# One core per sequence of a fused attention and spectral layer: row buffers at the end, output-weight lead, order at the head's end, complete running sums

## What was changed

Four edits. (1) The last 52 row tiles instead of the last 24 use the 24 large buffers in the dead part of `xnt`, in turn; each buffer has its own semaphores, and rows are loaded 20 ahead of the one being stored instead of 4 there. (2) An output job may start only when the jobs that release the load of the output weights ended more than 10 steps ago. (3) The last turns of the head have another order of key, score and value work. (4) From group 16 on the running sum takes all 16 steps, so the Z job multiplies one part instead of three (4 matmuls instead of 12) and is charged 2.5 slots instead of 5, and VectorE adds two more steps in each group.

```diff
@@ -20,8 +20,9 @@
 LN64 = float(np.log(64.0))
 SLOTS_A_PHASE = 6.7
 SLOTS_FIRST = 7.4
-ADDED = 14
+FEW_ADDED = 14
 NBIG = 24
+BIG_FROM = 124
 Z_SLOTS = 5.0
 OVERDRAW = 2.7
 ONE_PASS = 2
@@ -36,6 +37,10 @@
 
 def pair_of(g):
     return g // 8
+
+
+def added(g):
+    return FEW_ADDED if g < 16 else NST
 
 
 def d1_kinds(cp):
@@ -133,7 +138,7 @@
                 return chore_at.get(("W", kind[1], 9), s) < s - 3
             if kind[0][0] == "O":
                 need = [("Q", 56), ("Q", 57), ("V", 3, 15), ("K", 7, 1), ("F", 15)]
-                return all(ended_at.get(k, s) < s for k in need)
+                return all(ended_at.get(k, s) < s - 10 for k in need)
             if kind[0] == "Q" and kind[1] in EARLY_Q:
                 return ended_at.get(("V", 3, 15), s) < s
             return True
@@ -187,7 +192,7 @@
                 mine.append(c)
             if s >= NST and d == 2:
                 assert now is None
-                credit -= Z_SLOTS
+                credit -= Z_SLOTS if g <= 16 else 2.5
                 self.z_at[s] = self._begin(("Z", g - 1))
                 self._end(self.z_at[s])
             elif s >= NST and (s % 2 == 0 or now is None and p == 7 and not first
@@ -322,9 +327,14 @@
     def kbuf(p):
         return KB[:, (p % 2) * 4096:(p % 2 + 1) * 4096]
 
+    def row_at(n):
+        if n < BIG_FROM:
+            return n % NXH, n // NXH
+        return NXH + (n - BIG_FROM) % NBIG, (n - BIG_FROM) // NBIG
+
     def row_buf(n):
-        if n >= NROW - NBIG:
-            i = n - (NROW - NBIG)
+        i = row_at(n)[0] - NXH
+        if i >= 0:
             at = (i // 3) * 2048 + 512 + (i % 3) * 512
             return XNT.bitcast(F32)[:, at:at + 512]
         return xh(n)
@@ -385,10 +395,8 @@
         s_wq = [sem(f"wq_in{i}") for i in range(2)]
         s_wv = sem("wv_in")
         s_wo = sem("wo_in")
-        s_hl = [sem(f"half_in{i}") for i in range(NXH)]
-        s_hs = [sem(f"half_out{i}") for i in range(NXH)]
-        s_bl = sem("last_rows_in")
-        s_bs = sem("last_rows_out")
+        s_hl = [sem(f"half_in{i}") for i in range(NXH + NBIG)]
+        s_hs = [sem(f"half_out{i}") for i in range(NXH + NBIG)]
         s_ms = sem("memsets")
         s_st = sem("stats")
         s_rs = sem("rstd")
@@ -428,7 +436,7 @@
         def adds_at(s):
 
             g, d = divmod(s, NST)
-            return g * (ADDED - 1) + min(max(d, 1), ADDED - 1)
+            return sum(added(i) - 1 for i in range(g)) + min(max(d, 1), added(g) - 1)
 
 
         @blk.tensor
@@ -556,9 +564,9 @@
                 g = jobs[j][1]
                 b = pf[plan.bank[j]]
                 wait_consumed(te, plan.before[j])
-                te.wait_ge(s_add, (ADDED - 1) * (g + 1))
+                te.wait_ge(s_add, adds_at(NST * g + NST - 1))
                 te.wait_ge(s_ex, 2 * NST * (g + 1))
-                parts = [psb(g)] + [pbuf(NST * g + d) for d in range(ADDED, NST)]
+                parts = [psb(g)] + [pbuf(NST * g + d) for d in range(added(g), NST)]
                 last = 2 * len(parts) - 1
                 for n in range(2 * len(parts)):
                     e = parts[n // 2][:, (n % 2) * 1024:(n % 2 + 1) * 1024]
@@ -580,16 +588,15 @@
                     filler(j, i)
 
             te.wait_ge(s_id, 16)
-            for t in range(NTT + 5):
-                if t < NTT:
-                    transposes(t)
+            for t in range(NTT):
+                transposes(t)
                 if t == 4:
                     te.wait_ge(s_con, 3 * 16)
                     te.wait_ge(s_bz, 2 * 16)
-                if 8 <= t < NTT + 4 and t % 2 == 0:
+                if t >= 8 and t % 2 == 0:
                     values(t - 8)
                     values(t - 7)
-                if 4 <= t < NTT + 4:
+                if t >= 4:
                     if t % 4 == 0:
                         te.wait_ge(s_xt, t)
                     for j in plan.head[t - 4]:
@@ -597,6 +604,23 @@
                             filler(j, i)
                 if t >= 5:
                     scores(t - 5)
+            te.wait_ge(s_xt, NTT)
+            k7, va, vb = (plan.head[NTT - 4 + i][0] for i in range(3))
+            for i in range(8):
+                filler(k7, i)
+            scores(27)
+            values(24)
+            values(25)
+            scores(28)
+            for i in range(16):
+                filler(va, i)
+            scores(29)
+            values(26)
+            values(27)
+            scores(30)
+            for i in range(16):
+                filler(vb, i)
+            scores(31)
             for s in range(NST, NSTEP):
                 step(s)
             now, at = plan.open_at_end
@@ -650,7 +674,7 @@
                 s = u // 2
                 if u % 2 == 0 and s >= NP:
                     sc.wait_ge(s_pv, s - NP + 1)
-                    if (s - NP) % NST < ADDED:
+                    if (s - NP) % NST < added((s - NP) // NST):
                         sc.wait_ge(s_add, adds_at(s - NP))
                     else:
                         sc.wait_ge(s_z, (s - NP) // NST + 1)
@@ -722,10 +746,8 @@
                     op = v.tensor_scalar_mul(dst, b.rearrange("p (r k) -> p r k", r=2), 1.0 / D)
                 else:
                     n = plan.row_of[kind]
-                    if n < NROW - NBIG:
-                        v.wait_ge(s_hl[n % NXH], (n // NXH + 1) * 16)
-                    else:
-                        v.wait_ge(s_bl, NBIG * 16)
+                    b_at, use = row_at(n)
+                    v.wait_ge(s_hl[b_at], (use + 1) * 16)
                     op = v.tensor_tensor(row_buf(n), b, row_buf(n), ALU.add)
                 op.then_inc(s_con2, 1)
 
@@ -809,7 +831,7 @@
                     if g >= 2:
                         v.wait_ge(s_z, g - 1)
                     v.tensor_tensor(psb(g), pbuf(s - 1), pbuf(s), ALU.add).then_inc(s_add, 1)
-                elif 1 < d < ADDED:
+                elif 1 < d < added(g):
                     v.wait_ge(s_ex, 2 * s + 2)
                     v.wait_ge(s_add, adds_at(s) - 1)
                     v.tensor_tensor(psb(g), psb(g), pbuf(s), ALU.add).then_inc(s_add, 1)
@@ -884,33 +906,30 @@
 
             def load(n):
                 kind, r = plan.rows[n]
-                if n >= NXH:
-                    sp.wait_ge(s_hs[n % NXH], (n // NXH) * 16)
-                sp.dma_start(out=xh(n), in_=tile(x_d, r) if kind == "F" else part_d[r]
-                             ).then_inc(s_hl[n % NXH], 16)
-
-            sp.wait_ge(s_fil, plan.fil_ord[plan.where[("D1", 3, 7)]] + 1)
-            for n in range(AHEAD):
-                load(n)
-            def load_big(n):
-                if n == NROW - NBIG:
+                b_at, use = row_at(n)
+                if n == BIG_FROM:
                     sp.wait_ge(s_fil, max(plan.fil_ord[plan.where[k]] + 1
                                           for k in (("Q", 63), ("K", 7, 7), ("F", 63))))
-                r = plan.rows[n][1]
-                sp.dma_start(out=row_buf(n), in_=part_d[r]).then_inc(s_bl, 16)
-
+                if use:
+                    sp.wait_ge(s_hs[b_at], use * 16)
+                sp.dma_start(out=row_buf(n), in_=tile(x_d, r) if kind == "F" else part_d[r]
+                             ).then_inc(s_hl[b_at], 16)
+
+            sp.wait_ge(s_fil, plan.fil_ord[plan.where[("D1", 3, 7)]] + 1)
+            loaded = 0
             for n in range(NROW):
-                if n + AHEAD < NROW - NBIG:
-                    load(n + AHEAD)
-                if NROW - 3 * NBIG + 16 <= n < NROW - 2 * NBIG + 16:
-                    load_big(n + 2 * NBIG - 16)
+                ahead = n + AHEAD
+                if ahead >= BIG_FROM - 1:
+                    ahead = n + NBIG - 4
+                while loaded <= min(ahead, NROW - 1):
+                    load(loaded)
+                    loaded += 1
                 kind, r = plan.rows[n]
                 sp.wait_ge(s_con2, plan.con_ord[plan.where[(kind, r)]] + 1)
                 sp.dma_start(out=tile(out_d, r) if kind in ("O2", "OF") else part_d[r],
-                             in_=row_buf(n)).then_inc(s_hs[n % NXH] if n < NROW - NBIG else s_bs, 16)
-            for b in range(NXH):
-                sp.wait_ge(s_hs[b], len(range(b, NROW - NBIG, NXH)) * 16)
-            sp.wait_ge(s_bs, NBIG * 16)
+                             in_=row_buf(n)).then_inc(s_hs[row_at(n)[0]], 16)
+            for b in range(NXH + NBIG):
+                sp.wait_ge(s_hs[b], sum(row_at(n)[0] == b for n in range(NROW)) * 16)
 
         @blk.gpsimd
         def _(gp):
```

## What the kernel has to compute

```python
def reference(x, Wq, bq, Wk, bk, Wv, bv, Wo, bo, w_re, w_im, bias):   # x: (8, 4096, 1024)
    xn = layernorm(x)                                  # no scale, no shift
    q, k, v = (heads(xn @ W.T + b) for W, b in ((Wq, bq), (Wk, bk), (Wv, bv)))   # 16 heads of 64
    attn = softmax(q @ k.T / 8)                        # over all 4096 keys
    a = merge_heads(attn @ v) @ Wo.T + bo
    y = real(ifft(fft(xn) @ (w_re + 1j * w_im))) + bias
    return x + a + y
```

## The kernel as it stood

| | before |
|---|---|
| median of 3 runs | 2093.17 us (2091.93 to 2234.01) |
| profiled execution, its own time | 2104.33 us |
| span of its slowest core (the one profiled) | 2102.8 us |
| spans of the 8 cores | 2080.2 to 2102.8 us |
| granted TensorE clock of the cores, mean | 0.975 to 0.995 |
| ScalarE (ACT) busy | 1964.7 us, 93% |
| TensorE (PE) busy | 1940.3 us, 92% |
| VectorE (DVE) busy | 1565.7 us, 74% |
| DMA, mean over the span | 62 GB/s |

### One profiled run, no edit

How to read it: one execution, slowest core, us unless ns; L and a number is a source line. 1 busy time by engine, 2 the same in 40 slices (tenths; PEclk the granted TensorE clock), 3 DMA queues, 4 the chain that set the end, 5 groups by cost and what they waited for, 6 DMA issues and landing times.

```text
span 2102.8 us, 42575 instructions; the slowest of 8 cores (2080.2 to 2102.8 us)
## 1 busy us (share of the span) xinstructions
PE 1940.3 (92%) x12608; PEld 739.6 (35%) x12608; DVE 1565.7 (74%) x1809; ACT 1964.7 (93%) x2137; POOL 34.0 (2%) x67
## 2 busy tenths in 40 slices
PE   4989988899999999999999999999998999999967
PEld 3532233234443333443333333334443333333312
DVE  5857898897777777677767776777676787777777
ACT  4878999999999999999999999999998999999976
POOL 0000001000000000000000000000000000000000
PEclk9888999999999999999999999999999999999998
DMA  7432003110011111001121111210002222233483
GB/s 214 141 76 40 12 2 61 24 36 1 2 30 56 61 51 41 1 1 34 51 71 51 46 56 61 61 41 12 6 1 51 81 91 90 92 111 102 137 260 130
DMA packets 65974, 130.78 MB, mean 62 GB/s; under 512 B 7776, under 2 KB 8800, under 8 KB 65632
## 3 DMA queue, kind: packets, MB, share of 16 engines
q1 hardware_dynamic: 55440, 110.65, 16.2%
q0 software_dynamic: 9744, 17.31, 5.4%
q10 hardware_dynamic: 576, 0.09, 0.0%
HBM read 99.19 MB, written 46.14 MB: 69 GB/s over the span
## 4 chain that ended last, share of the span: by engine, by line
PE 67%; ACT 10%; issue 9%; DVE 8%; DMA 4%; SPq 0%; ACTq 0%; DVEq 0%; POOL 0%; POOLq 0%
PE pS L533 21%; PE pO L548 18%; ACT pbuf L658 10%; PE pF L512 5%; PE pF L471 4%; PE pF L480 4%; PE pF L457 4%; PE pF L565 4%; PE pF L464 3%; DVE psum_p L815 2%; DMA out<-xh 2%; DMA slots<-x 1%; DVE qbuf L706 1%; PE pS L442 1%; PE pS L471 1%
## 5 line engine op out<-in xcount | busy, mean ns | idle before, releaser
L658 ACT ACTIVATE pbuf<-pS 128x1024 f16<-128x1024 f32 x2048 | 1905.4, 1073 | 83.9 <-PE pS L535 74.3
L815 DVE TENSOR_TENSOR psum_p<-psum_p,pbuf 128x2048 f16<-128x2048 f16 x768 | 938.9, 1223 | 151.4 <-ACT pbuf L658 134.4
L533 PE MATMUL pS<-qbuf,kbuf 64*128 64x512 f16 x1888 | 629.9, 385 | 48.5 <-ACT pbuf L658 17.3
L535 PE MATMUL pS<-qbuf,kbuf 64*128 64x512 f16 x1888 | 635.9, 388 | 0.0
L548 PE MATMUL pO<-pbuf,slots 128*64 128x512 f16 x2048 | 548.4, 390 | 2.9 <-DVE po_copy L803 1.5
L550 PE MATMUL pO<-pbuf,slots 128*64 128x512 f16 x2048 | 548.6, 390 | 0.0
L533 PEld LDWEIGHTS pS<-qbuf,kbuf 64*128 64x128 f16 x1888 | 150.2, 93 | 528.4 <-issue 519.0
L548 PEld LDWEIGHTS pO<-pbuf,slots 128*64 128x64 f16 x2048 | 185.1, 110 | 295.4 <-issue 191.5
L550 PEld LDWEIGHTS pO<-pbuf,slots 128*64 128x64 f16 x2048 | 185.6, 110 | 0.0
L729 DVE TENSOR_TENSOR xh<-pF,xh 128x512 f32<-128x512 f32 x152 | 104.5, 687 | 91.3 <-PE pF L484 54.9
L512 PE MATMUL pF<-xnt,slots 128*128 128x512 f16 x496 | 127.4, 384 | 34.7 <-DVE xh L729 20.4
(11 more groups left out here) (80 smaller groups left out, 1226.2 us busy)
## 6 DMA issues: line engine op xcount, KB each, us to landing
part_scr<-xh SPq DMA_DIRECT2D x112, 256.0 KB, 2.1
xh<-part_scr SPq DMA_DIRECT2D x88, 256.0 KB, 2.9
slots<-x SPq DMA_DIRECT2D x32, 512.0 KB, 3.8
xh<-x SPq DMA_DIRECT2D x64, 256.0 KB, 3.0
out<-xh SPq DMA_DIRECT2D x40, 256.0 KB, 3.8
xnt<-part_scr SPq DMA_DIRECT2D x24, 256.0 KB, 4.7
out<-xnt SPq DMA_DIRECT2D x24, 256.0 KB, 2.2
wkb<-wk POOLq DMA_DIRECT2D x8, 256.0 KB, 5.6
```

The costliest lines, as they stand in the source:

```text
L533: te.matmul(b[:, 0:512], k[0:64, kc * 128:(kc + 1) * 128], q[0:64, :], start=True, stop=True)
L535: te.matmul(b[:, 512:1024], k[64:128, kc * 128:(kc + 1) * 128], q[64:128, :], start=True, stop=True, tile_position=(64, 0)).then_inc(s_sc, 1)
L658: sc.activation(pbuf(s)[:, (u % 2) * 1024:(u % 2 + 1) * 1024], ps[sbuf_of(u)], AF.Exp, bias=-LN64, scale=0.125).then_inc(s_ex, 1)
L815: v.tensor_tensor(psb(g), psb(g), pbuf(s), ALU.add).then_inc(s_add, 1)
```

## Forecast, written ahead of the run

ScalarE's exponentials, busy 1905.4 us, were taken to set the pace, so only its 83.9 us of idle time could be won. The terms 12 + 7 + 2 + 2 = 23 us of 2093 gave 2070 us, 8 in 10 between 2055 and 2089.

## Measured

Faster: a run takes 0.8% less time than it did.

| | before | changed |
|---|---|---|
| median | 2092.5 us | 2075.9 us (2075.3 to 2076.5) |
| ratio, 95% interval | | 0.992 (0.9897 to 0.9944) |
| spans of the 8 cores, profiled execution | 2080.2 to 2102.8 us | 2067.2 to 2074.3 us |
| ScalarE, TensorE, VectorE busy | 1964.7, 1940.3, 1565.7 us | 1962.8, 1882.3, 1679.2 us |

The kernel became 16 to 17 us faster, 0.8%. Slow executions, in which the cores of a die show a lower granted clock (the 2234.01 us of before is counted as one), are left out of every median here. The profiled execution of before was 2104.3 us: two of its cores, among them the slowest, had a granted TensorE clock of 0.81 for some 200 us of the head, while the two other cores of their die read 1.00 (exponential 0 to 30 took 92.4 us on those two, 82.2 us on the six others). So its span is not the number to compare.

The account below looks back on a forecast made before the run.

Parts of the forecast that it names:

- Row loads at the end: Near the end: 20 rows of lead and 24 buffers hide store landings, taking away 12 of ScalarE's 13.3 us wait.
- Output weights: At the one wait for the output weights: ten steps, about 19 us, remove ScalarE's 7.3 us wait, gaining 7 us.
- The head's end: At the head's end, mostly bound by TensorE: the new order moves no work and wins 2 of 8.9 us.
- Complete sums: Per group: TensorE relieved by 8 matmuls, 2 us gained in all; VectorE pays 117 us, little of it reaching the end.
- The second reason of the prediction: In the output jobs: complete sums also empty the output backlog earlier, named beside their 2 us, without its own size.
- The slower rival: In each group: late sums delay Z job and `pbuf` release, exposing half of 117 us, about 2130 us; no separate chance.

## Afterwards

### Why the prediction was partly wrong

The kernel went from 2092.5 to 2075.9 us. The main cause of the gain is two waits that ended: with the row loads of before put back the kernel took 2084.6 us (8.6 us lost), and with the ten steps' lead of the output weights taken out 2083.7 us (7.8 us lost). The prediction had ScalarE as the pace and these two waits as the larger part of the gain, which held. Its sum of 23 us, for 2070 us, was too large: about 16.5 us were measured. Three of its four terms failed: complete sums (2 us, measured a loss of 1.9 us), row loads (12 us, measured 8.6 us) and the head (2 us, nothing measured).

- **Row loads at the end: right cause, size too large.** The prediction took 12 of the 13.3 us that ScalarE waited between 2000 and 2060 us. The rows edit gave 8.6 us in the whole time, and 7.9 us in the last stage, from exponential 1984 to 2047 (76.9 us with the old loads, 69.0 us in the changed kernel). VectorE's wait for row loads, 12.8 us in the kernel before and 12.6 us with the old loads put back, ended entirely. The mis-sized step was to give nearly all of ScalarE's wait to the loads, without splitting it by place. The stage lost time in another way too, at the starts of the last two groups. There TensorE's next output job waits for `pF`, the one bank that these jobs write, while VectorE works off the transposes, the product and the sums. These places kept their loss: steps 994 to 997 took 12.0 us before and 11.5 us after, steps 1010 to 1013 took 11.7 and 12.4 us. The steps between them, 998 to 1009, went from 32.0 to 23.3 us, and took 29.5 us with the old loads. With no output job in the five steps behind the Z job the stage took 59.2 us, so these jobs make the 9.8 us that the changed kernel still loses there. With just one job moved it took 67.0 us, so the first of these jobs alone is not the cause. Whether it is the shared bank or the work of these jobs on a busy VectorE was not separated.
- **Output weights: right.** 7 us forecast, 7.8 us measured. The stage with the first output job went from 67.5 to 60.3 us, and back to 67.8 us with the lead taken out. ScalarE loses more than TensorE's 5.9 us wait. A likely reason, not isolated, is the lower granted clock behind it: it read 0.72 over 10 us, and 1.00 in the changed kernel. The Trainium skill, page "TensorE: Matmul & The Clock Gate", section "Part 1: The HAM clock gate", says that an array which has been idle runs at 1.2 GHz and a busy one at 2.4 GHz. The trace agrees: two output matmuls behind a 2.65 us wait took 1.01 us together at a granted clock of 0.50, and 0.59 us at 1.00.
- **The head's end: 2 us forecast, nothing found.** The new order brought exponential 30 forward by 2.7 us (82.2 to 79.5 us behind the first), and the next stretch took it back (36.0 to 39.7 us), so exponential 64 came 119.2 us behind the first in both. With the old order the changed kernel took 2074.7 and 2076.4 us. The error was to take a part of ScalarE's wait as won where TensorE had the same work to do. Which wait takes the 2.7 us back was not isolated; that stretch alone varies from 34 to 41 us over the cores of all these kernels.
- **Complete sums: 2 us gain forecast, 1.9 us loss measured.** With sums over 14 steps the changed kernel took 2074.0 us. TensorE's 31 us of relief bought nothing that can be seen, since ScalarE sets the pace nearly everywhere. The second reason of the prediction, an earlier emptying of the output backlog, was wrong: `Plan` caps the credit every second step, and the first O2 job starts in step 981 with and without the edit. VectorE's 114 us more are nearly all hidden, as predicted, but not at the end. 1.4 us show in the last stage, at the start of the last group (steps 1010 to 1013 take 12.4 us, and 10.3 us with sums over 14 steps). Another 0.6 us show behind the last exponential, where the last Z job waits 1.3 us for the last addition.
- **The slower rival**, half of the added VectorE time exposed for about 2130 us, did not come: from exponential 512 to 1536 the two kernels differ by 0.3 us.

The four single effects (8.6 + 7.8 - 1.9 + about 0 = 14.5 us) leave 2 us of the measured 16.5 unassigned. The slowest of 8 cores sets the time, and before, the cores differed by up to 7 us in the last stage (73.5 to 80.4 us); in the changed kernel they lie within 2.5 us (66.8 to 69.2). In one execution of each kernel the medians over the cores, added over all stages, fell by only some 13 us, so the slowest core gained more than the middle ones. Whether that spread makes up the 2 us was not tested.

### What to carry to other kernels

When an engine's wait is to be taken away, split it by place and by what ended each piece before putting a size on the gain: a stage can hold two limits, and the second keeps its part (here 9.8 us of a stage that lost about 19). In this program the load of a row waits for the store that used its buffer. So with B buffers and a lead of L loads, B - L rows must last as long as a store's landing and the issues behind it. Two rows of 1.9 us did not cover 6.3 us. Four rows and a lead of twenty left no wait, though the landings were also shorter there (2.6 us instead of 4.8). Relief on an engine that does not set the pace was worth nothing measurable here, and its price on another shows at the end, where less is left to hide it.

### What the runs showed that was not expected

- TensorE's time in waits, added up, is a poor measure of loss. In the changed kernel it waited 12.2 us for rows from 1990 to 2060 us, but ScalarE's 8.6 us fell only at the two group starts, which hold 6.6 us of that, in pieces of up to 2.6 us. The other 5.6 us, in pieces of at most 0.7 us, cost ScalarE nothing. With no output job behind a Z job 5.5 us in eight such pieces cost nothing either. The longest piece tells them apart, not the sum.
- Work moved out of the paced part is dear behind it: 12 output jobs behind the last scores added 26.9 us (44.1 - 17.2), 2.24 us each, at a mean granted clock of 0.63 from 2040 to 2090 us. Within the steps such a job costs TensorE 0.59 us.
